# Transposing the attention probabilities as two row tiles of 64 queries in a neighborhood-attention and LSTM kernel

## The chip, the cores and the metric

The kernel runs on one core of one Trainium2 chip. The metric is the device time of one execution in microseconds; the kernel before takes 5090.39 us (median of 3 runs, 5090.05 to 5091.95).

## The reference

One layer over `x` of shape (8, 256, 64, 64), all in float32. It has two parts.

```
x = x + conv(layernorm over channels of x)      # local attention
t = tokens of x                                  # 8 x 4096 x 256
t = t + lstm(layernorm of t)                     # a recurrence over 4096 steps
```

The local attention cuts the image into blocks of 8 x 8 queries. Each block sees a window of 14 x 14 = 196 keys around it, in 8 heads of 32 channels:

```
attn = softmax(q * scale @ k.T + bias_y + bias_x, masked outside the image)   # 64 x 196 per block and head
out  = attn @ v                                                               # 64 x 32
out  = w_out @ out + b_out
```

The second part is a recurrence with three gates per step (sigmoid, tanh, sigmoid). The change doesn't touch it.

## The kernel before

The attention runs over 64 rows of blocks (8 images, 8 rows of blocks in each). A row has 512 tokens and is cut into 8 *units*: a unit is two neighboring blocks (`par` 0 and 1) times four heads. The queries of the two blocks lie on the two halves of the 128 partitions, so the probabilities of a unit are a tile of 128 queries x 4 heads x 196 keys (`probs`, four buffers).

Each engine has its program written out by hand, with semaphores between them. For a unit the steps are these, with their lines in the kernel before:

- `scores` (TensorE, L547): eight products into the two banks `S_BANK` and the one behind it, on quarters of the array: the rows by half of the channels, the columns by block.
- `largest` (VectorE, L900): the negated maximum of each query and head.
- `weigh` (ScalarE, L764): four exponentials with their sums.
- `invert_sums` (VectorE, L906), `divide_probs` (GpSimd, L1100).
- `turn_probs` (TensorE, L557): eight transposes of 128 queries x 98 keys into two banks, one for each half of the keys (`kh`).
- `keep_turned`: ScalarE copies the first bank to SBUF (L771), VectorE the second (L911); both write `p_t`.
- `weigh_values` (TensorE, L575): sixteen products of 98 keys x 32 channels with 64 queries, on four column pieces of the array. Its waits are for both copies.

The order on TensorE is the loop in `step`: in step u stand the scores of unit u, then the values of unit u-3, then the transposes of unit u-2. Between them stands work for other rows: means and variances (L435, L440), the spreading of a column (L447), projections of keys, values and queries two rows ahead (L486, L504), relative positions of the next row (L523, L527), and the output projection of the row before (L486). ScalarE and VectorE begin each step with the copy of the turned probabilities of unit u-3. ScalarE goes on with the exponentials of unit u, an evacuation of a projection (L727, L732), and the placing of queries (L754). VectorE goes on with the maximum, with other evacuations (L916, L924, L891) and the reciprocal.

A product in float32 is two instructions in the trace, a transpose is one. So a unit's scores are 16 instructions there (L547 x16), its values 32 (L575 x32) and its transposes 8 (L557 x8).

`wait_alone` and `await_alone` put a wait into an instruction of its own, which also counts up a semaphore that nobody waits for; `await_` and `wait_ge` leave it to the compiler whether a wait is carried by the next instruction.

Of the kernel before, what the change touches and what calls it, by code (L numbers as in the profile page):

```python
# [27 lines left out]
ACT = mybir.ActivationFunctionType  # L28
# [3 lines left out]
P = 128  # L32
# [5 lines left out]
HPG = HEADS // G  # L38
# [4 lines left out]
Q = BLK * BLK  # L43
KEYS = WIN * WIN
KH = KEYS // 2
# [6 lines left out]
BUFS = 4  # L52
UNITS = NB // 2 * G
# [22 lines left out]
def metaformer(nc, x, wq, wk, wv, wo, b_out, rel_y, rel_x, U, V, bias, ident_d, mean_d, onehot_d, mask_d, out):  # L76
    ctx = ExitStack()
    with ctx:
# [3 lines left out]
        def sem(name):  # L82
            return ctx.enter_context(nc.semaphore(name))
# [12 lines left out]
        def carve(*shape):  # L96
            n = 1
            for s in shape:
                n *= s
            v = arena[:, at[0]:at[0] + n]  # L100
            at[0] += n
            assert at[0] <= arena.shape[1], at[0]
            if len(shape) == 1:
                return v
            names = "abcde"[:len(shape)]
            return v.rearrange(f"p ({' '.join(names)}) -> p {' '.join(names)}", **dict(zip(names, shape)))
# [18 lines left out]
        ident = carve(P)  # L125
# [3 lines left out]
        k_st = carve(G, BAND)  # L129
        v_st = carve(TILES, C)  # L130
        probs = [carve(HPG, KEYS) for _ in range(BUFS)]
        p_t = [carve(2, HPG, P) for _ in range(2)]
        o_b = [carve(G, BAND) for _ in range(2)]
        tn_b = carve(G, BAND)
        xs = carve(BAND)
# [24 lines left out]
        ps = ctx.enter_context(nc.psum_tensor("ps", [P, 8, 512], F32))  # L160
        S_BANK, PT_BANK, O_BANK, STAT_BANK = 0, 2, 4, 5
# [23 lines left out]
        rc_ready, pn_ready = sem("rc_ready"), sem("pn_ready")  # L185
        pt_ready, pt0_evac, pt1_evac = sem("pt_ready"), sem("pt0_evac"), sem("pt1_evac")
# [20 lines left out]
        def count(n, per, more=0):  # L207

            return n[0] * (2 * per) + (n[1] * per + more)

        def par_count(n, per):

            return n[0] * per + ((n[1] // 2 + 1) * per)
# [4 lines left out]
        def await_(eng, s, value, last=None):  # L218

            if isinstance(value, int):  # L220
                value = value if last is None else min(value, last)
                if value <= 0:
                    return
            eng.wait_ge(s, value)

        def wait_alone(eng, s, value):

            eng.wait_ge(s, value)
            eng.sem_inc(passed, 1)

        def await_alone(eng, s, value, last=None):
            if isinstance(value, int):
                value = value if last is None else min(value, last)
                if value <= 0:
                    return
            wait_alone(eng, s, value)
# [193 lines left out]
        def _(pe):  # L430
# [119 lines left out]
                last.then_inc(s_ready, 1)  # L550

            def turn_probs(n, u):
                pe.wait_ge(pn_ready, count(n, UNITS, u + 1))
                for kh in range(2):
                    await_(pe, (pt0_evac, pt1_evac)[kh], count(n, UNITS, u))
                    for s in range(HPG):
                        last = nc.tensor.transpose(ps[0:KH, PT_BANK + kh, P * s:P * s + P],  # L557
                                                   probs[u % BUFS][:, s, KH * kh:KH * kh + KH], ident)
                    last.then_inc(pt_ready, 1)

            def weigh_values(n, u):

                duo, g = divmod(u, G)
                if u == 0:
                    pe.wait_ge(v_loaded[n[1] % 2], par_count(n, 16 * 2 * NB))
                pe.wait_ge(pt0_evac, count(n, UNITS, u + 1))
                pe.wait_ge(pt1_evac, count(n, UNITS, u + 1))
                if g == 0:
                    await_(pe, o_evac, count(n, DUOS, duo))
                for kh in range(2):  # L570
                    for par in range(2):
                        for j in range(HPG):
                            slot, h = 2 * (j % 2) + j // 2, HPG * g + j
                            lo = P * g + Q * par
                            last = mm(ps[D * j:D * j + D, O_BANK, lo:lo + Q],  # L575
                                      v_t[n[1] % 2][0:KH, 2 * duo + par, kh, D * h:D * h + D],
                                      p_t[u % 2][0:KH, kh, slot, Q * par:Q * par + Q],
                                      start=(kh == 0 and par == 0), stop=(kh == 1 and par == 1), skip_group_check=True)
                last.then_inc(o_ready, 1)

# [10 lines left out]
            def step(n):  # L591
                before, past, after, ahead, far = row(n, -1), row(n, -2), row(n, 1), row(n, 2), row(n, 3)
                for u in range(UNITS):
# [8 lines left out]
                    if u >= 3:  # L602
                        weigh_values(n, u - 3)
                    elif exists(before):
                        weigh_values(before, u + UNITS - 3)
# [22 lines left out]
                    if u >= 2:  # L628
                        turn_probs(n, u - 2)
                    elif exists(before):  # L630
                        turn_probs(before, u + UNITS - 2)
# [25 lines left out]
            all_rows(pe, step)  # L657
            end, past = (0, ROWS - 1), (0, ROWS - 2)
            weigh_values(end, UNITS - 3)
            turn_probs(end, UNITS - 2)  # L660
            mean2(past)
            weigh_values(end, UNITS - 2)
# [47 lines left out]
        def _(act):  # L710
            copy = nc.scalar.activation
# [56 lines left out]
            def keep_turned(n, u):  # L768
                await_(act, o_ready, count(n, UNITS, u - 1))
                act.wait_ge(pt_ready, count(n, 2 * UNITS, 2 * u + 1))  # L770
                copy(p_t[u % 2][0:KH, 0].rearrange("p l q -> p (l q)"), ps[0:KH, PT_BANK, :], ACT.Copy).then_inc(pt0_evac, 1)  # L771

            def step(n):
                before, past, after, ahead, far = row(n, -1), row(n, -2), row(n, 1), row(n, 2), row(n, 3)
                for u in range(UNITS):
                    if u >= 3:
                        keep_turned(n, u - 3)
                    elif exists(before):
                        keep_turned(before, u + UNITS - 3)
                    weigh(n, u)  # L780
                    if u in (0, 1) and exists(ahead):
                        keep_keys(ahead, u)
                    if u == 2 and exists(ahead):
                        keep_values(ahead, 0)
                        keep_values(ahead, 1)
                    if u == 3 and exists(ahead):
                        keep_queries(ahead, 0)
                        keep_queries(ahead, 1)
                    if u == 4:
                        if exists(far):  # L790
                            root1(far)
                        if exists(past):
                            root2(past)
                    if exists(after):
                        place_queries(after, u)
# [19 lines left out]
            for u in range(3):  # L815
                keep_turned(end, UNITS - 3 + u)
# [29 lines left out]
        def _(dve):  # L846
            tt, ts, stt, cp = (nc.vector.tensor_tensor, nc.vector.tensor_scalar, nc.vector.scalar_tensor_tensor,
                               nc.vector.tensor_copy)
# [59 lines left out]
            def keep_turned(n, u):  # L908
                await_(dve, o_ready, count(n, UNITS, u - 1))
                dve.wait_ge(pt_ready, count(n, 2 * UNITS, 2 * u + 2))  # L910
                cp(p_t[u % 2][0:KH, 1].rearrange("p l q -> p (l q)"), ps[0:KH, PT_BANK + 1, :]).then_inc(pt1_evac, 1)  # L911

            def keep_result(n, duo):
                await_(dve, y_ready, count(n, 2, -2))
# [11 lines left out]
            def step(n):  # L926
                before, past, after, far = row(n, -1), row(n, -2), row(n, 1), row(n, 3)
                for u in range(UNITS):
                    if u >= 3:
                        keep_turned(n, u - 3)  # L930
                    elif exists(before):
                        keep_turned(before, u + UNITS - 3)
# [41 lines left out]
            all_rows(dve, step)  # L974
            end, past = (0, ROWS - 1), (0, ROWS - 2)
            keep_turned(end, UNITS - 3)
            residual(past, 1)
            keep_result(end, 2)
# [289 lines left out]
```

## Time and profile before

| | before |
|---|---|
| median of 3 runs | 5090.39 us |
| the profiled execution, its time | 5089.95 us |
| its span, first to last instruction | 5088.1 us |
| mean granted TensorE clock, as a share of 2.4 GHz | 0.933 |
| PE busy | 4645.4 us (91%) |
| PEld (weight loads, beside PE) busy | 3662.9 us (72%) |
| ACT busy | 2886.5 us (57%) |
| DVE busy | 2519.4 us (50%) |
| POOL busy | 1670.5 us (33%) |

PE is TensorE, ACT ScalarE, DVE VectorE, POOL GpSimd. The attention part takes about the first 3300 us, the recurrence the rest. The chain of waits is followed back from the last instruction; a share of it for a line is time in which nothing else could have gone on. A busy engine that is not on this chain costs nothing. [...]

### The profile page before, as it was taken

Reading aid. Unit: us, or ns where it says so; the run is one execution under the profiler, and the core shown is the slowest. Engines: PE = TensorE matmul, PEld = TensorE weight load, DVE = VectorE, ACT = ScalarE, POOL = GpSimd, SP = SyncE. Lnnn points to the kernel's source line nnn. Section 1 sums busy time; section 2 is a strip of 40 time slices with the busy share of each in tenths; the row PEclk is TensorE's granted clock in tenths of the full one; section 3 lists DMA queues with packets and bytes.
Section 4 is the critical chain, followed back from the end, with each engine's and each line's share of the span. In section 5 each row is a group of like instructions: output and inputs, shape, how many; then the busy total and the mean of one; then the engine's idle time right before and its main releaser. Section 6 shows DMA issues by size and latency. Waiting matters only on the chain.

```text
span 5088.1 us, 145911 instructions
## 1 busy us (share of the span) xinstructions
PE 4645.4 (91%) x55808; PEld 3662.9 (72%) x55808; DVE 2519.4 (50%) x4046; ACT 2886.5 (57%) x8057; POOL 1670.5 (33%) x1046
## 2 busy tenths in 40 slices
PE   6899999999999999999999999879999999999998
PEld 3566666666666666666666666569999999999998
DVE  2555555555555555555555555533444444444443
ACT  3666666666666666666666666734444444444443
POOL 2434343434343434343443434310122222222221
PEclk8989898989898989899898989989999999999999
DMA  4444444444444444444444444440102210220200
GB/s 127 114 108 118 109 114 113 111 116 108 118 109 114 112 114 109 116 111 115 111 115 111 115 107 117 110 153 0 66 0 99 99 58 41 99 99 0 99 33 33
DMA packets 737432, 486.10 MB, mean 96 GB/s; under 512 B 548858, under 2 KB 683002, under 8 KB 733308
## 3 DMA queue, kind: packets, MB, share of 16 engines
q1 hardware_dynamic: 737020, 479.59, 33.7%
q8 instruction: 383, 6.28, 0.5%
q14 instruction: 29, 0.24, 0.0%
HBM read 310.92 MB, written 168.57 MB: 94 GB/s over the span
## 4 chain that ended last, share of the span: by engine, by line
PE 75%; issue 8%; DVE 8%; ACT 7%; POOL 1%; DVEq 0%; ACTq 0%; DMA 0%; SPq 0%; POOLq 0%
PE ps L486 17%; PE ps L695 15%; PE ps L688 12%; PE ps L575 6%; PE ps L557 6%; PE ps L547 5%; PE ps L504 5%; DVE arena L1005 3%; ACT arena L754 3%; PE ps L523 3%; PE ps L435 2%; PE ps L527 2%; PE ps L447 1%; PE ps L440 1%; ACT arena L764 1%
## 5 line engine op out<-in xcount | busy, mean ns | idle before, releaser
L1100 POOL TENSOR_TENSOR arena<-arena 128x784 f32<-128x784 f32 x512 | 764.3, 1493 | 1767.7 <-DVE arena L906 1767.5
L764 ACT ACTIVATE arena<-ps,arena 128x196 f32<-128x196 f32 x2048 | 841.3, 422 | 685.3 <-DVE arena L900 684.5
L831 ACT ACTIVATE arena<-ps,gate_bias 128x128 f32<-128x128 f32 x1824 | 571.0, 364 | 801.6 <-PE ps L695 801.6
L695 PE MATMUL ps<-arena 128*128 128x128 f32 x7296 | 872.1, 276 | 54.9 <-DVE arena L1011 53.0
L486 PE MATMUL ps<-arena 128*128 128x512 f32 x1536 | 905.1, 727 | 3.7 <-DVE arena L874 2.8
L695 PEld LDWEIGHTS ps<-arena 128*128 128x128 f32 x7296 | 839.0, 192 | 69.0 <-DVE arena L1011 66.9
L688 PE MATMUL ps<-arena 128*128 128x128 f32 x7296 | 867.0, 276 | 11.2 <-POOL arena L1140 11.2
L688 PEld LDWEIGHTS ps<-arena 128*128 128x128 f32 x7296 | 841.6, 192 | 11.6 <-issue 11.6
L911 DVE COPY arena<-ps 98x512 f32<-98x512 f32 x512 | 353.9, 691 | 579.8 <-PE ps L557 575.9
L575 PE MATMUL ps<-arena 98*32 98x64 f32 x16384 | 361.3, 233 | 284.2 <-DVE arena L911 143.6
L575 PEld LDWEIGHTS ps<-arena 98*32 98x32 f32 x16384 | 277.2, 116 | 465.5 <-issue 411.6
L557 PEld LDWEIGHTS ps<-arena 128*98 128x98 f32 x4096 | 465.9, 130 | 192.0 <-issue 178.0
L754 ACT ACTIVATE arena<-arena 32x512 f32<-32x512 f32 x512 | 578.2, 1129 | 9.5
L486 PEld LDWEIGHTS ps<-arena 128*128 128x128 f32 x1536 | 334.5, 234 | 339.0 <-issue 317.4
L1140 POOL COPY arena<-arena 128x1024 f32<-128x1024 f32 x76 | 150.1, 1975 | 1270.8 <-PE ps L695 1258.0
L900 DVE TENSOR_REDUCE arena<-ps 128x4 f32<-128x784 f32 x512 | 498.3, 973 | 100.5 <-PE ps L547 95.1
L557 PE MATMUL ps<-arena 128*98 128x128 f32 x4096 | 538.4, 275 | 0.0
L1003 DVE TENSOR_TENSOR arena<-arena 128x256 f32<-128x256 f32 x304 | 136.2, 448 | 803.3 <-ACT arena L831 803.3
L547 PE MATMUL ps<-arena 64*64 64x196 f32 x8192 | 498.9, 362 | 13.4 <-ACT arena L764 8.9
L891 DVE TENSOR_TENSOR arena<-ps,arena 32x512 f32<-32x512 f32 x512 | 351.9, 687 | 173.1 <-PE ps L527 161.1
L764 ACT ACTIVATION_READ_ACCUMULATOR arena<-ps,arena 128x1 f32 x2048 | 414.4, 202 | 0.0
L906 DVE RECIPROCAL arena<-arena 128x4 f32<-128x4 f32 x512 | 89.8, 175 | 584.8 <-ACT arena L764 582.8
(60 smaller groups left out, 4702.2 us busy)
## 6 DMA issues: line engine op xcount, KB each, us to landing
arena<-v_scratch SPq DMA_DIRECT2D x1024, 98.0 KB
arena<-in_x SPq DMA_DIRECT2D x128, 512.0 KB, 4.3
arena<-k_scratch SPq DMA_DIRECT2D x256, 225.5 KB, 3.9
arena<-tn_scratch SPq DMA_DIRECT2D x9, 4096.0 KB, 21.4
k_scratch<-arena SPq DMA_DIRECT2D x64, 512.0 KB, 3.6
v_scratch<-arena SPq DMA_DIRECT2D x64, 512.0 KB, 4.7
t_scratch<-arena SPq DMA_DIRECT2D x256, 128.0 KB, 4.2
tn_scratch<-arena SPq DMA_DIRECT2D x256, 128.0 KB, 3.3
```

The source lines that it names most:

```text
L486: last = mm(ps[:, bank, :], w[:, kt, m * P:(m + 1) * P], rhs(kt), start=(kt == 0), stop=(kt == G - 1))
L547: last = mm(ps[Q * par:Q * par + Q, S_BANK + hl, 256 * a:256 * a + KEYS], q_a[n[1] % 2][dims, pair, i, Q * hl:Q * hl + Q], keys_of(k_line[ ...
L557: last = nc.tensor.transpose(ps[0:KH, PT_BANK + kh, P * s:P * s + P], probs[u % BUFS][:, s, KH * kh:KH * kh + KH], ident)
L575: last = mm(ps[D * j:D * j + D, O_BANK, lo:lo + Q], v_t[n[1] % 2][0:KH, 2 * duo + par, kh, D * h:D * h + D], p_t[u % 2][0:KH, kh, slot, Q ...
L688: mm(ps[:, 3 * (r % 2) + k, COLS * m:COLS * m + COLS], w_u[:, k, kt, P * m:P * m + P], src[:, kt, :], start=(m == 0 and kt == 0), stop=Fal ...
L695: last = mm(ps[:, 3 * (r % 2) + k, COLS * m:COLS * m + COLS], w_h[:, k, kt, P * m:P * m + P], prev[:, kt, :], start=False, stop=(m == G - ...
L754: copy(dst.rearrange("p (x o) q -> p o x q", o=2), q_b[n[1] % 2][lo:lo + D, g, :].rearrange("p (o q x) -> p o x q", q=Q, o=2), ACT.Copy)\
L764: last = copy(probs[u % BUFS][:, s, :], ps[:, S_BANK + s // 2, 256 * (s % 2):256 * (s % 2) + KEYS], ACT.Exp, bias=nmx[u % BUFS][:, s:s + 1 ...
L831: last = nc.scalar.activation(gate[k][:, COLS * m:COLS * m + COLS], ps[:, 3 * (r % 2) + k, COLS * m:COLS * m + COLS], GATES[k], bias=gate_ ...
L900: nc.vector.tensor_reduce(nmx[u % BUFS], s, AX_X, ALU.max, negate=True).then_inc(mx_ready, 1)
L911: cp(p_t[u % 2][0:KH, 1].rearrange("p l q -> p (l q)"), ps[0:KH, PT_BANK + 1, :]).then_inc(pt1_evac, 1)
L1100: nc.gpsimd.tensor_tensor(probs[u % BUFS], probs[u % BUFS], rc[u % BUFS].unsqueeze(2).to_broadcast([P, HPG, KEYS]), ALU.mult)\
```

## The change

Each half of the 128 queries (each block, `par`) is now transposed by itself: 64 partitions of `probs` against the matching 64 x 64 corner of the identity. A unit has sixteen transposes of 64 x 98 in place of eight of 128 x 98. They alternate between the two halves of the rows of the array, and a bank now holds one block with both halves of its keys, where it held both blocks with one half. `p_t` has its indices in the new order; the copies move the same number of elements, 98 x 512 each. All three waits of `turn_probs` now stand ahead of the first transpose, and both banks are handed on by the last pair of transposes.

```diff
-        p_t = [carve(2, HPG, P) for _ in range(2)]
+        p_t = [carve(2, 2, HPG, Q) for _ in range(2)]
...
             def turn_probs(n, u):
-                pe.wait_ge(pn_ready, count(n, UNITS, u + 1))
+                wait_alone(pe, pn_ready, count(n, UNITS, u + 1))
+                await_alone(pe, pt0_evac, count(n, UNITS, u))
+                await_alone(pe, pt1_evac, count(n, UNITS, u))
                 for kh in range(2):
-                    await_(pe, (pt0_evac, pt1_evac)[kh], count(n, UNITS, u))
                     for s in range(HPG):
-                        last = nc.tensor.transpose(ps[0:KH, PT_BANK + kh, P * s:P * s + P],
-                                                   probs[u % BUFS][:, s, KH * kh:KH * kh + KH], ident)
-                    last.then_inc(pt_ready, 1)
+                        for par in range(2):
+                            rows = slice(Q * par, Q * par + Q)
+                            lo = Q * (HPG * kh + s)
+                            last = nc.tensor.transpose(ps[0:KH, PT_BANK + par, lo:lo + Q],
+                                                       probs[u % BUFS][rows, s, KH * kh:KH * kh + KH], ident[rows, rows])
+                            if kh == 1 and s == HPG - 1:
+                                last.then_inc(pt_ready, 1)
...
             def weigh_values(n, u):
...
-                                      p_t[u % 2][0:KH, kh, slot, Q * par:Q * par + Q],
+                                      p_t[u % 2][0:KH, par, kh, slot, :],
```

On TensorE, in step 0 of a row, the order before runs from the mean and the projection of keys (L435, L486) through the values of unit 5 (L575) to the transposes of unit 6 (L557) and the scores of unit 1 (L547):

```order
L435 MATMUL ps<-arena 128x512 [waits xn_ready,xs1_ready]
L486 MATMUL ps<-arena 128x512 [waits r_evac,xn_ready]
L486 MATMUL ps<-arena 128x512
L575 MATMUL ps<-arena 32x64 [waits pt1_evac,pt0_evac]
L575 MATMUL ps<-arena 32x64 x15
L557 MATMUL ps<-arena 98x128 [waits pt0_evac,pn_ready]
L557 MATMUL ps<-arena 98x128 x3
L557 MATMUL ps<-arena 98x128 [waits pt1_evac]
L557 MATMUL ps<-arena 98x128 x3
L547 MATMUL ps<-arena 64x196 [waits p_ready]
```

The same place with the change, where the transposes are L561 and the values L580:

```order
L435 MATMUL ps<-arena 128x512 [waits xn_ready,xs1_ready]
L486 MATMUL ps<-arena 128x512 [waits r_evac,xn_ready]
L486 MATMUL ps<-arena 128x512
L580 MATMUL ps<-arena 32x64 [waits pt1_evac,pt0_evac]
L580 MATMUL ps<-arena 32x64 x15
L561 MATMUL ps<-arena 98x64 [waits pn_ready,pt0_evac,pt1_evac]
L561 MATMUL ps<-arena 98x64 x15
L547 MATMUL ps<-arena 64x196 [waits p_ready]
```

No other work moved: the transposes keep their place, twice as many of half the width, and the wait for the second bank moved from the fifth transpose to the first.

## Rows read from the trace of the kernel before

**Rows 1.** The page's chain that ended last, shares by line.

```profile
PE ps L486 17%; PE ps L695 15%; PE ps L688 12%; PE ps L575 6%; PE ps L557 6%; PE ps L547 5%; PE ps L504 5%; DVE arena L1005 3%; ACT arena L754 3%; PE ps L523 3%; PE ps L435 2%; PE ps L527 2%; PE ps L447 1%; PE ps L440 1%; ACT arena L764 1%
```

**Rows 2.** Waits from 300 to 3300 us: us in total, times, longest us.

```profile
PE ps L575 <- DVE arena L911: 141.6, 83, 2.5
...
PE ps L575 <- ACT arena L771: 104.6, 121, 1.1
...
PE ps L547 <- ACT arena L764: 5.4, 6, 1.4
```

**Rows 3.** The chain through one row: start us, us, what.

```profile
1575.63 3.67 PE ps L504 x16
...
1595.05 0.49 ACT arena L771
...
1595.65 1.08 PE ps L575 x32
...
1600.65 0.87 PE ps L557 x8
...
1608.72 0.70 DVE arena L911
...
1610.30 3.59 PE ps L486 x4
1613.89 0.87 PE ps L557 x8
...
1616.64 1.72 PE ps L486 x4
...
1618.94 1.01 PE ps L557 x8
1619.95 0.82 PE ps L547 x16
...
1624.35 0.89 PE ps L557 x8
...
1626.92 3.67 PE ps L504 x16
...
1632.45 0.49 ACT arena L771
...
1637.31 0.87 PE ps L557 x8
```

**Rows 4.** Stretches: length, busy of PE, PEld, DVE, ACT, POOL; clock; DMA share, GB/s.

```profile
148.10:195.80 47.70, 42.70 (x637) 29.02 (x632) 25.04 (x41) 33.14 (x91) 17.53 (x12) 0.96 0.40 111
195.80:244.40 48.60, 43.94 (x651) 30.22 (x644) 27.50 (x45) 33.59 (x92) 20.64 (x14) 0.96 0.47 119
1575.60:1626.90 51.30, 46.74 (x648) 31.60 (x645) 28.00 (x45) 33.30 (x92) 20.64 (x14) 0.90 0.46 114
...
1593.15:1599.98 6.83, 5.88 (x56) 3.54 (x56) 3.29 (x7) 6.41 (x15) 1.25 (x2) 0.50 0.33 97
1610.22:1613.63 3.41, 3.41 (x12) 1.38 (x5) 1.46 (x3) 2.86 (x9) 1.15 (x1) 0.50 0.02 5
```

**Rows 5.** Groups by line, 300 to 3300 us: busy us, mean ns | idle before.

```profile
L557 PEld LDWEIGHTS ps<-arena 128*98 128x98 f32 x3781 | 429.9, 130 | 180.1 <-issue 167.5 <-POOL arena L1100 0.2
...
L440 PEld LDWEIGHTS ps<-arena 128*128 128x128 f32 x928 | 108.0, 191 | 5.4
```

**Rows 6.** Timeline of weight loads: start, busy us, engine, line, operation, out<-in, count.

```profile
1567.75 0.17 PEld L557 LDWEIGHTS ps<-arena 128*98 128x98 f32 x2
...
1590.33 0.52 PEld L440 LDWEIGHTS ps<-arena 128*128 128x128 f32 x4
```

**Rows 7.** Timeline of ScalarE and VectorE ahead of unit 7's values.

```profile
1572.48 0.61 ACT L727 ACTIVATE arena<-ps 128x512 f32<-128x512 f32 x1
...
1573.11 1.15 ACT L754 ACTIVATE arena<-arena 32x512 f32<-32x512 f32 x1
...
1574.14 0.69 DVE L911 COPY arena<-ps 98x512 f32<-98x512 f32 x1 [1.33 <-PE ps L557]
1574.28 0.60 ACT L771 ACTIVATE arena<-ps 98x512 f32<-98x512 f32 x1
```

More of the change, by code:

```diff
@@ L770, in keep_turned @@
                 act.wait_ge(pt_ready, count(n, 2 * UNITS, 2 * u + 1))
-                copy(p_t[u % 2][0:KH, 0].rearrange("p l q -> p (l q)"), ps[0:KH, PT_BANK, :], ACT.Copy).then_inc(pt0_evac, 1)
+                copy(p_t[u % 2][0:KH, 0].rearrange("p h l q -> p (h l q)"), ps[0:KH, PT_BANK, :], ACT.Copy).then_inc(pt0_evac, 1)
             def step(n):
@@ L910, in keep_turned @@
                 dve.wait_ge(pt_ready, count(n, 2 * UNITS, 2 * u + 2))
-                cp(p_t[u % 2][0:KH, 1].rearrange("p l q -> p (l q)"), ps[0:KH, PT_BANK + 1, :]).then_inc(pt1_evac, 1)
+                cp(p_t[u % 2][0:KH, 1].rearrange("p h l q -> p (h l q)"), ps[0:KH, PT_BANK + 1, :]).then_inc(pt1_evac, 1)
             def keep_result(n, duo):
```

## The prediction

> **What bounds the kernel now.** I read the chain of work that ended last first. By line it is nearly all TensorE: the projections (L486), then the recurrence that follows the attention part (L695, L688), with the transposes of L557 at 6% [rows 1]. The change touches only the attention part, so I then asked who keeps TensorE waiting there: in 3000 us of it TensorE waits for the copies of the turned probabilities, 141.6 us for VectorE's (L911) and 104.6 us for ScalarE's (L771), and practically never for the exponentials (5.4 us) [rows 2]. The stage is therefore TensorE's own work plus a few stalls, and a transpose is worth its time only where it stands on the chain.
>
> The chain of one row of blocks shows where that is [rows 3]. It runs from one run of L504 (1575.63) to the next (1626.92) and on into the next row. Five of a row's eight groups of transposes stand on it: in the order of one row they belong to units 3 (1600.65), 5 (1613.89), 6 (1618.94), 7 (1624.35) and 1 (1637.31). Those of units 2, 4 and 0 are missing: there the chain is on ScalarE or VectorE, and TensorE ends the transposes while it waits for a copy that hangs behind other work of that engine (ScalarE's L771 at 1595.05, VectorE's L911 at 1608.72, L771 at 1632.45). Making those three shorter only lengthens the wait behind them.
>
> Last I looked at the granted clock. A settled row is 51.3 us at a mean clock of 0.90, and in it stand two stretches at 0.50: one of 6.83 us and one of 3.41 us, each behind one of the two long stalls. Two early rows, which end before this pattern has set in, take 47.7 and 48.6 us at 0.96 [rows 4]. So the clock is worth several us per row, more than the transposes, and this is where I am least sure.
>
> **What the change does, and the price.** Eight transposes of 128 queries become sixteen of 64, alternating between the two halves of the rows, each half with its own bank. They gain only if the two halves run side by side.
>
> *Side by side?* The scores (L547) already use such halves. Sixteen instructions of 196 columns end in 0.82 us [rows 3]. One after another, at L486's rate (0.43 us for 512 columns, from 1.72 us for four), they would need 16 x 0.165 = 2.6 us; so about three of their four pieces of the array run at once, and they too write the same partitions of two banks. I take full overlap of two.
>
> *Streaming.* 64 columns at L486's rate are 64/512 x 0.43 = 0.054 us a pair, and eight pairs are 0.43 us.
>
> *Weight load.* One load of 98 columns lasts 0.130 us, but the two at 1567.75 last together 0.17: the second starts about 0.045 us after the first [rows 5, 6]. That is shorter than the 0.054 us that a pair streams, so the loads stay hidden. The upper bound is an ordinary load, L440's: one of 128 columns lasts 0.191 us and four last 0.52, so they follow each other every (0.52 - 0.19)/3 = 0.11 us [rows 5, 6], or 0.084 us for 98. I take 0.045, since it is the same instruction with the same columns. [...]
>
> *Change of layout.* Unit 6's transposes directly follow L575, which uses the array in column pieces; they cost 1.01 us where those behind an L486 cost 0.87 [rows 3]. So entering a new division of the array costs 0.14 us: the array runs empty and the first weight load lies open. Before, seven groups of eight stood behind work of the full array and did not pay this; now all eight do. The change back, ahead of the scores, is paid before and after alike.
>
> So a group costs 0.14 + 0.43 + 0.01 (the second half of the last pair) = 0.58 us. Against 0.87 that is 0.29 less, against 1.01 it is 0.43 less.
>
> *The copies.* They move as many elements as before, in the same order of addresses. But bank 0 used to be ready after half of the transposes; now both banks are ready at the end. ScalarE's copy so starts up to 0.4 us later relative to the start of the group, and both engines start together. After unit 7 this decides: ScalarE goes from the exponentials through L727 (1572.48) and L754 (1573.11) to L771, which ends at 1574.88, 0.05 us behind VectorE's copy (1574.14 + 0.69) [rows 7]. ScalarE doesn't wait for the transposes there, it comes late by itself. So unit 7's 0.29 us buys nothing; I enter it at zero. For units 1, 3, 5 the copies have 2 us and more of other TensorE work ahead of their reader. Unit 6's copies hang on the end of the transposes, which comes earlier.
>
> *Waits.* Three waits now stand alone ahead of each group, against one alone and two on instructions. All three are long fulfilled there (the values of unit u-1 have just waited for the same copies), and TensorE's queue holds the L486, L504 or L440 meanwhile. Behind L575 the cover is thin; I enter 0, at most 0.15 us for unit 6. L575 reads its moving data in runs of 64 as before: nothing.
>
> Sum per row: 3 x 0.29 + 0.43 = 1.30 us. Over 63 rows (the first has little ahead of it) 82 us.
>
> *Clock.* In a settled row the stretches at half clock cost: the first covers the chain from 1595.65 to its end at 1599.98, 4.33 us, half of it lost, 2.17 us; the second is covered with work, 1.7 us lost (L486 takes 3.59 us there and 1.72 elsewhere). Both stalls stay, and each grows by 0.29 us, so I expect both stretches to stay. But a shorter row shifts against them. If the first came to lie wholly over work it would cost 3.4 us, 1.25 more; if it were missing, 2.17 less. I take 0.25 us per row given back, nearer to no change, since the same stalls call it; 63 x 0.25 = 16 us.
>
> Forecast: 82 - 16 = 66 us less. The profiled execution took 5089.95 us (span 5088.1), 0.44 below the median of 5090.39, so the median should come to 5024 us, 1.3% less.
>
> **Rivals.**
> *The low clock takes it all back.* The settled rows repeat with the same stretches in the same places. If each row loses at the half clock what it gains, the pitch stays where it is: at most 1.25 us more can go into the first stretch, almost exactly the 1.30 us. Then only some five early rows gain, 7 us: 5083 us. For it speaks how regular the rows are; against it that the gain is as large as the whole margin. 0.11.
> *The load sets the pace.* A pair at 0.084 us: 0.09 for emptying, 8 x 0.084, and the last stream 0.05 make 0.82 us: 0.05 less for units 1, 3 and 5, 0.19 less for unit 6, 0.34 per row, 21 us: 5069 us. The 0.045 us above speak against it. 0.07. [...]
> *No empty array between full width and two halves of the rows.* Then 0.14 us fewer for units 1, 3 and 5: 26 us more, 4998 us. No row shows this change of layout, every other one pays. 0.10.
> *The halves run one after the other* (slower). If transposes don't overlap as L547 does, a pair is 2 x 0.054 = 0.107 us and a group 0.14 + 0.86 = 1.00 us: 0.13 more for units 1, 3, 5 and 7, nothing for 6, 0.52 per row: 5123 us. It decides from (0.87 - 0.14)/8 = 0.091 us per pair on. L547's overlap speaks against it. 0.05.
> *A third stretch at half clock*, at the shorter wait before unit 0's copy (1632.45), which also grows by 0.29 us: 1.7 lost, 1.3 gained, 25 us in all: 5115 us. No row shows one there. 0.03.
>
> **How the numbers follow.** Forecast 0.64, the rivals as given. The forecast's own range is 4965 to 5065: the low end has one first stretch missing in three rows (63 x 2.17/3 = 46 us) and part of the give-back gone, the high end gives 0.9 us per row back. With the two rivals of 4998 and 5069 inside, 4965 to 5075 holds 0.81. Faster by over 0.2% (about what a measurement of this kernel can tell from no change) are the forecast and those two: 0.81; within it the first rival, 0.11; slower the last two, 0.08.
>
> **What would show it.** Sixteen transposes behind an L486 in about 0.58 us on the chain, about 0.14 us of it before they get going; pairs about 0.055 us apart; the same pieces of ScalarE and VectorE ahead of the three stalls; L771 ahead of unit 7's values. A pair at 0.08 or 0.11 us shows the second or fourth rival. A row of 51.3 us again at about 0.90, with groups of 0.58 us, shows the first. The mean clock of the attention part says whether the give-back is right: I expect 0.89 to 0.91. A row well under 49 us would prove the clock term wrong.

## The result and the profile after

The changed kernel takes 5190.80 us (median of 4 runs, 5188.93 to 5192.01), the kernel before 5091.17 us beside it (4 runs, 5090.05 to 5093.09): a ratio of 1.0193, 95% interval 1.0178 to 1.0209. It is 1.9% slower, where 1.3% faster was forecast. The profiled execution has a span of 5190.2 us at a mean clock of 0.920. TensorE is busy 121 us less than before, as wanted, and idle all the more:

```profile
PE 4524.2 (87%) x59904; PEld 3493.2 (67%) x59904; DVE 2518.3 (49%) x4046; ACT 2897.3 (56%) x8057; POOL 1671.8 (32%) x1046
```

The page's chain of waits, from which the prediction started [rows 1], is of no use after the change: it breaks off in the attention part, and its shares by engine add up to 37%:

```profile
PE 29%; DVE 5%; ACT 2%; issue 1%; POOL 0%; DMA 0%; SPq 0%; ACTq 0%; DVEq 0%; POOLq 0%
```

The waits answer better. Of the kernel after, TensorE's, from 300 to 3300 us (total, times, longest):

```profile
PE ps L580 <- ACT arena L776: 202.0, 226, 2.0
PE ps L580 <- DVE arena L916: 152.1, 56, 2.7
PE ps L547 <- issue: 104.1, 27, 4.3
```

The first two are those of [rows 2] with new line numbers: the copies are waited for 108 us longer in sum (354.1 against 246.2). The third is new. "Issue" means that no other engine, as far as the profile shows, holds the instruction back; it strikes the scores (L547) 27 times, 3.9 us each. Before the change the same line of the view came to 1.0 us in all. The timeline of TensorE shows where (start, busy us, out<-in, count, idle time before):

```profile
1547.14 0.69 PE L580 MATMUL ps<-arena 98*32 98x64 f32 x32 [2.71 <-DVE arena L916]
1547.77 1.98 PE L486 MATMUL ps<-arena 128*128 128x512 f32 x4
1549.68 0.65 PE L561 MATMUL ps<-arena 64*98 64x64 f32 x16
1554.00 1.59 PE L547 MATMUL ps<-arena 64*64 64x196 f32 x16 [3.66 <-issue]
1555.51 2.07 PE L435 MATMUL ps<-arena 128*128 128x512 f32 x2
1557.38 2.85 PE L486 MATMUL ps<-arena 128*128 128x512 f32 x4
1560.16 0.65 PE L580 MATMUL ps<-arena 98*32 98x64 f32 x32
1560.82 0.66 PE L561 MATMUL ps<-arena 64*98 64x64 f32 x16
1561.40 0.89 PE L547 MATMUL ps<-arena 64*64 64x196 f32 x16
...
1567.59 0.65 PE L580 MATMUL ps<-arena 98*32 98x64 f32 x32 [0.24 <-ACT arena L776]
```

TensorE stands still between unit 5's transposes and the next row's first scores, in every second row. After the stall it runs at its lower level for a while (granted clock 0.50 from 1554.0 to 1557.4 us; scores 1.59 us, where those at 1561.40 take 0.89). The rows alternate so: measured from one L504 to the next, and averaged over 57 settled rows, 50.3 and 55.4 us, 52.76 in the mean, against 51.20 before. 1.56 us for 64 rows is 100 us, which is the whole difference. Two such rows, as windows (columns as in [rows 4]):

```profile
2147.50:2203.00 55.50, 45.25 (x727) 29.14 (x719) 27.88 (x45) 33.55 (x92) 20.65 (x14) 0.88 0.41 105
2203.00:2253.20 50.20, 43.92 (x716) 28.27 (x708) 27.78 (x45) 33.49 (x92) 20.67 (x14) 0.90 0.45 115
```

Every second row is a sign of a loop: TensorE's program for the settled rows is a loop of two rows per pass (`all_rows`, L242), and it ends exactly there, behind step 7, whose last work is L486 and the transposes of unit 5. For L242 the profile shows the loop's own instructions in TensorE's queue (ns min/median/max, start). The kernel after, all passes, then the pass of the timeline above:

```profile
L242 PEldq COMPARE_BRANCH  x28: 83/3384/3925, 386.1 to 3242.9; - x28
...
L242 PEldq COMPARE_BRANCH  x1: 3325/3325/3325, 1549.8 to 1549.8; - x1
```

The kernel before, all passes, then the pass behind the projection at 1507.83:

```profile
L242 PEldq COMPARE_BRANCH  x28: 83/3475/3925, 381.5 to 3146.3; - x28
...
L242 PEldq COMPARE_BRANCH  x1: 3485/3485/3485, 1507.9 to 1507.9; - x1
```

The branches of the same loop on the other four engines, in the kernel after:

```profile
L242 ACTq COMPARE_BRANCH  x28: 40/45/45, 384.5 to 3241.4; - x28
...
L242 DVEq COMPARE_BRANCH  x28: 50/56/72, 386.3 to 3243.1; - x28
...
L242 POOLq COMPARE_BRANCH  x28: 40/45/45, 386.4 to 3243.2; - x28
...
L242 SPq COMPARE_BRANCH  x28: 40/45/54, 390.5 to 3247.5; - x28
```

Each kernel has 28 of these instructions on TensorE, one at the end of each pass. The first 27, behind which another pass follows, last 3.3 to 3.9 us before and after; the last one (at 3242.9 us after, at 3146.3 before), behind which the loop is over, lasts the 83 ns that the lines give as the shortest. On the other four engines all 28 last 40 to 72 ns. What differs is when it starts: before, at 1507.9, 0.1 us behind the start of the projection, so that the projection and the eight transposes ran while the branch was on its way; after, at 1549.8, 2.0 us behind that start, when the projection is over and the first transpose has begun.

### The profile page after: what moved, and what is told of

Its sections match the earlier page's. It is cut to its first block and busy times, and to the rows that moved or that the text cites. A ratio compares the mean times of both kernels' runs of the same rounds, so it can differ in the third digit from the quotient of the medians.

```text
span 5190.2 us, 155126 instructions
## 1 busy us (share of the span) xinstructions
PE 4524.2 (87%) x59904; PEld 3493.2 (67%) x59904; DVE 2518.3 (49%) x4046; ACT 2897.3 (56%) x8057; POOL 1671.8 (32%) x1046
## 5 line engine op out<-in xcount | busy, mean ns | idle before, releaser
L486 PE MATMUL ps<-arena 128*128 128x512 f32 x1536 | 898.3, 723 | 3.7 <-DVE arena L879 2.8
L580 PE MATMUL ps<-arena 98*32 98x64 f32 x16384 | 365.4, 234 | 393.1 <-ACT arena L776 219.7
L580 PEld LDWEIGHTS ps<-arena 98*32 98x32 f32 x16384 | 279.7, 117 | 562.8 <-issue 497.7
L547 PE MATMUL ps<-arena 64*64 64x196 f32 x8192 | 483.8, 353 | 121.7 <-issue 104.4
L486 PEld LDWEIGHTS ps<-arena 128*128 128x128 f32 x1536 | 325.8, 227 | 341.1 <-issue 320.6
L561 PEld LDWEIGHTS ps<-arena 64*98 64x98 f32 x8192 | 284.5, 132 | 298.0 <-issue 289.6
L776 ACT ACTIVATE arena<-ps 98x512 f32<-98x512 f32 x512 | 299.3, 585 | 184.2 <-PE ps L561 180.4
L547 PEld LDWEIGHTS ps<-arena 64*64 64x64 f32 x8192 | 277.3, 139 | 181.9 <-issue 128.2
```

What stands on the lines that cost most here:

```text
L486: last = mm(ps[:, bank, :], w[:, kt, m * P:(m + 1) * P], rhs(kt), start=(kt == 0), stop=(kt == G - 1))
L547: last = mm(ps[Q * par:Q * par + Q, S_BANK + hl, 256 * a:256 * a + KEYS], q_a[n[1] % 2][dims, pair, i, Q * hl:Q * hl + Q], keys_of(k_line[ ...
L580: last = mm(ps[D * j:D * j + D, O_BANK, lo:lo + Q], v_t[n[1] % 2][0:KH, 2 * duo + par, kh, D * h:D * h + D], p_t[u % 2][0:KH, par, kh, slo ...
```

## The experiments

**Theory 1**: the branch at the end of TensorE's loop lost its cover. Sixteen transposes are twice as many instructions; the theory is that TensorE's sequencer gets only so far ahead of the array and, with sixteen pairs of load and matmul in the way, begins the branch 1.9 us later (2.0 us behind the start of the projection in place of 0.1), with less work left to cover it. **Theory 2**: data come late, the scores wait for keys, queries or a bank. **Theory 3**: it is the waits that now stand alone, or the new order of the indices.

*e1: four rows per pass, 14 loop ends in place of 28.*

```diff
-            all_rows(pe, step)
+            for n in range(4):
+                step((0, n))
+            with pe.Fori(0, (ROWS - 8) // 4) as quad:
+                for n in range(4):
+                    step((quad * 2 + 2, n))
+            for n in range(4):
+                step((ROWS // 2 - 2, n))
```

> The change, with TensorE's loop over four rows per pass in place of two: 14 ends of the loop in place of 28, all else equal. Theory 1 (the branch at the loop's end, 3.3 us in the trace of the change, has lost its cover, and costs an odd row 55.4 us where an even one takes 50.3): half of the stalls go, 14 x 5.1 = 71 us, 5120 us. Theory 2 (the scores of the next row's unit 0 wait for their data, keys or placed queries, that come late): nothing goes, 5190 us, and the wait stands in every second row as before.

Measured 5115.49 us, ratio 1.0047 (1.0029 to 1.0065): half the ends, and some three quarters of the loss is gone. The wait halves with them:

```profile
PE ps L547 <- issue: 52.0, 20, 4.4
```

*e4: the change, but unit 5 keeps its eight transposes of 128 (and its old place in `p_t`). e10: the mirror, only unit 5 in the new form. e9: all units in the old form, only the lone waits and the new order of indices stay.*

```diff
             def turn_probs(n, u):
...
+                if u in (5,):
+                    for kh in range(2):
+                        for s in range(HPG):
+                            last = nc.tensor.transpose(ps[0:KH, PT_BANK + kh, P * s:P * s + P],
+                                                       probs[u % BUFS][:, s, KH * kh:KH * kh + KH], ident)
+                        last.then_inc(pt_ready, 1)
+                    return
```

(e10 has `(0, 1, 2, 3, 4, 6, 7)` there, e9 all eight.)

> The change, but unit 5's transposes, which stand ahead of the loop's end, in the old form: 8 of 128 queries in place of 16 of 64; all other units in the new form. Theory 1, with the reason that 32 entries do not fit into the queue behind the projection and the sequencer so reaches the branch 1.6 us later: it reaches it early again, the stall of 3.7 us shrinks to about 1, 5100 to 5120 us. If instead only the shorter cover counts (the projection at full clock), the stall stays at 3 us or more: 5165 to 5190 us. Theory 2: 5190 us.

Measured 5067.07 us, 0.9950 (0.9936 to 0.9964): better than expected, and faster than the kernel before.

> The mirror of e4: all units transposed in the old form, only unit 5, ahead of the loop's end, in the new form. Theory 1 (16 transposes don't fit into the queue behind the projection, the sequencer waits until the first of them starts, and only then issues the branch): the stall of some 4 us is back in every second row, 28 x 4 to 5 us, 5200 to 5230 us. If the shorter cover alone counted, 0.3 us per pass: about 5100 us.

Measured 5206.18 us, 1.0231 (1.0212 to 1.0249). One group of sixteen transposes per row brings the whole loss, and e10 shows best why. From its timeline, and the branch in its queue:

```profile
1547.48 3.68 PE L486 MATMUL ps<-arena 128*128 128x512 f32 x4
1551.09 0.66 PE L568 MATMUL ps<-arena 64*98 64x64 f32 x16
1555.89 0.93 PE L547 MATMUL ps<-arena 64*64 64x196 f32 x8 [4.14 <-issue]
```
```profile
L242 PEldq COMPARE_BRANCH  x1: 3867/3867/3867, 1551.2 to 1551.2; - x1
```

Here the projection takes 3.68 us at the lower clock, as long as before, and would cover the branch. But the branch starts only at 1551.2, behind the first transpose. It is the start that decides, not the length of the cover. Nor is it the sequencer's own pace: in every pass of the kernel after and of e10 the branch starts 0.11 us behind the first transpose, whether the projection ahead of it takes 1.9 or 3.6 us. In these two kernels the branch waits for the array.

> Of the change only the three waits that stand alone ahead of each group, and the index order of the copies; all units transposed in the old form, 8 of 128 queries. Theory 3 (the lone waits make TensorE's sequencer late at the loop's end): most of the loss appears, 5150 us or more. Theory 1: the waits take the sequencer some 0.3 us, the branch stays covered: 5088 to 5105 us.

Measured 5057.62 us, 0.9931 (0.9914 to 0.9947). The waits and the order of indices cost nothing; the kernel is 34 us faster than before, although its branch has a median of 4.5 us at its end. Theory 3 falls. Why it gains is open; its mean row has 6.0 us at half clock, that of the kernel before 10.2.

*e2 and e3: the end of TensorE's loop moved to the middle of step 3, behind the projection of queries (eight matmuls, 3.7 us); e2 with the change, e3 the kernel before.*

```diff
-            all_rows(pe, step)
+            cut = 7
...
+            with pe.Fori(2, ROWS // 2 - 2) as half:
+                step((half, 0), cut)
+                step((half, 1))
+                step((half, 2), 0, cut)
```

> The change, with TensorE's loop of two rows cut at another place: its end stands behind the projection of queries in step 3 (3.4 us of queued products) and no longer behind unit 5's transposes. Theory 1: the branch is covered by the products, all 28 stalls go, 28 x 5.1 = 143 us, 5048 us, rows of 50.3 us all alike. Theory 2: the wait ahead of unit 0's scores stays, 5190 us.

Measured 5183.02 us, 1.0185 (1.0167 to 1.0204): missed.

> The kernel before with the same new place of the loop's end. Theory 1: the branch (3.5 us in its trace too) was already covered there, by the output projection at half clock and unit 5's transposes, so nothing moves: 5085 to 5095 us. If the old place cost the kernel before something as well, it gets faster, by up to some tens of us; then part of what e2 gains is not the change's.

Measured 5107.08 us, 1.0024 (1.0012 to 1.0037), 12 us above what was expected. The stall went along to the transposes behind the queries. In e2, its wait and its branch:

```profile
PE ps L561 <- issue: 92.0, 54, 2.8
```
```profile
L676 PEldq COMPARE_BRANCH  x28: 83/4389/4839, 406.4 to 3250.1; - x28
```

The branch of e3:

```profile
L671 PEldq COMPARE_BRANCH  x28: 83/5832/6255, 406.3 to 3181.8; - x28
```

The branch is longer at this place (median 4.4 us, in e3 5.8 us and up to 6.3) and still not covered. The 54 waits are two in each pass: one of 1.2 us in the mean where the branch ends, and one of 2.2 us amid the sixteen transposes, where TensorE's queue stands still a second time. SP's loads of values run at the time (two of 98 KB are issued during the branch that starts at 1563.9 us in e2); that they hold the branch back was not tested.

*e7: TensorE's program written out for all 64 rows, no loop. e8: the same for the kernel before.*

```diff
-            all_rows(pe, step)
+            for n in range(ROWS):
+                step((0, n))
```

> The change, with TensorE's program for all 64 rows written out, so without any branch in the attention part. Theory 1: what the branches cost the change is gone, all rows take what its even rows take, 50.3 us: 28 x 5.1 = 143 us less than the change, about 5047 us. That is then also what the transposes themselves are worth, against the kernel before. If the code of so long a program came late as well, or if the stall were a wait for data, 5100 us or more.

Measured 5030.55 us, 0.9876 (0.9860 to 0.9893). The stall ahead of the scores is gone. Theory 2 falls with it: the data come as they did.

> The kernel before, TensorE's program written out in the same way. Theory 1: its branches (3.5 us each) were covered, nothing moves, 5085 to 5095 us. If they cost something there too, it gets faster, and the gap to e7 is smaller than 44 us.

Measured 5029.15 us, 0.9875 (0.9859 to 0.9892): missed by 56 us at least. The kernel before also gains 62 us without its loop, and so without loops the change is worth nothing. Two questions follow: where the cheaper transposes go, and what the loop cost the kernel before.

*Where the cheaper transposes go: f1 to f4.* **Theory 4**: without the branches the half clock takes back what the transposes gain. Into e7 (f1), e8 (f2), the change (f3) and the kernel before (f4) go seven products per row that nobody reads, of 256 columns, three ahead of unit 2's transposes and four ahead of unit 4's, ahead of the two long stalls behind which the clock falls (to 0.50 for 6.83 and 3.41 us [rows 4]). Everything else is computed as before. (f2 and f4 also get a wait for the first bank's copy that stands alone ahead of these products; f1 and f3 have it already.)

```diff
                 await_alone(pe, pt1_evac, count(n, UNITS, u))
+                for i in range({2: 3, 4: 4}.get(u, 0)):
+                    mm(ps[:, PT_BANK, 0:C], mean_w, w_o[:, i % G, :], start=True, stop=True)
```

> The change with TensorE's program written out (as e7), plus products that nobody reads in the two long stalls of a row: three of 256 columns ahead of unit 2's transposes, four ahead of unit 4's, 0.43 us each, into a bank that the transposes then overwrite. They lie where TensorE waits anyway. Theory 4 (without the branches, the half clock took back what the transposes gain): the clock of the attention part rises from 0.91 to nearly 1, a row falls from 50.1 to 46 to 47 us, 5031 - 60 x 3.8 = 4800 to 4840 us. If the clock stays low, or the products stand in the way: 5020 us or more.

Measured 4932.34 us, 0.9688 (0.9672 to 0.9704), 92 us above what was expected and still the fastest kernel of this study.

> The kernel before, written out (as e8), with the same products in the same places. Theory 4: its row falls to 47.4 us, 5029 - 60 x 2.7 = 4870 us, and the gap to f1 is what the transposes save with the clock out of the way, 1.3 us a row by the prediction's sum, 75 us. If f1 and f2 end alike, it was not the clock: the prediction's 1.3 us per row were not on the path.

Measured 5019.62 us, 0.9858 (0.9841 to 0.9874), 150 us above: both were expected to drop further. The difference between the two, 87 us or 1.4 us per row, is a little more than the 75 us expected. It is not the worth of the transposes alone, as the products cost the kernel before something too: its rows without any half clock take 49.16 us in f2, while the twenty rows of e8 that still have 3.4 us of it take 48.67. Why they gain 98 us in f1 and only 10 in f2 was not separated further. The windows from 300 to 3100 us of e7, e8, f1 and f2, in this order:

```profile
300.00:3100.00 2800.00, 2439.09 (x39574) 1589.43 (x39573) 1557.89 (x2460) 1872.86 (x5139) 1153.60 (x782) 0.91 0.46 115
```
```profile
300.00:3100.00 2800.00, 2560.50 (x36052) 1746.69 (x36051) 1557.52 (x2464) 1865.49 (x5151) 1153.82 (x783) 0.92 0.45 115
```
```profile
300.00:3100.00 2800.00, 2519.52 (x41799) 1691.00 (x41797) 1605.34 (x2546) 1949.40 (x5321) 1183.55 (x804) 0.99 0.47 119
```
```profile
300.00:3100.00 2800.00, 2600.67 (x36851) 1836.02 (x36850) 1550.92 (x2464) 1885.83 (x5153) 1155.53 (x785) 0.98 0.45 115
```

Divide TensorE's idle time (2800 less PE busy) by the rows in the stretch (55.9, 55.9, 57.8 and 56.0, from mean rows of 50.12, 50.06, 48.47 and 50.01 us). Without the products the change lets TensorE idle 6.46 us per row in place of 4.28: 2.17 more, as much as its busy time fell. With the products, and the clock at 0.98 and 0.99, it is 4.86 against 3.56: 1.30 more. Most of the time goes into waits for the copies, 337.8 us in e7 and 249.0 in e8 by the first two lines of each. From 300 to 3300 us (the trace names no releaser for the second long wait of a row here and calls it "issue"; by its place and length it is that for VectorE's copy):

```profile
PE ps L580 <- ACT arena L777: 186.6, 233, 1.9
PE ps L580 <- issue: 151.2, 64, 2.6
...
PE ps L547 <- ACT arena L760: 21.3, 19, 1.2
```
```profile
PE ps L575 <- issue: 134.5, 59, 2.3
PE ps L575 <- ACT arena L772: 114.5, 149, 1.6
```

In f1 the wait for ScalarE's copy is 114.3 us, and that for its placing of queries 67.0 us (f2: 57.9 and 52.0): with the clock high (0.99, f2: 0.98), the two longest waits are for ScalarE.

> The change with its loop of two rows, plus the products. Theory 1 and 4 together: rows as in f1, and 28 branches of 3.4 us and 0.6 us of waits behind them, with nothing left to do after 0.5 us: 28 x 3.7 = 104 us over f1.

Measured 5061.47 us, 0.9939 (0.9923 to 0.9956): 129 us over f1, so the loop still costs the change most of the 160 us between it and e7.

> The kernel before with its loop, plus the products. Theory 1: with the projection at full clock (1.7 us in place of 3.6) and 0.9 us of transposes, some 1.5 us of the branch lie open: 28 x 1.5 = 42 us over f2. If the branch were covered whatever the clock: as f2.

Measured 5181.21 us, 1.0173 (1.0156 to 1.0190): 162 us over f2, missed by far. Its timeline, and its queue (the branch, the first wait of the new pass, the register instruction behind it):

```profile
1543.58 1.98 PE L486 MATMUL ps<-arena 128*128 128x512 f32 x4
1545.40 1.04 PE L561 MATMUL ps<-arena 128*98 128x128 f32 x8
1550.58 0.93 PE L547 MATMUL ps<-arena 64*64 64x196 f32 x8 [4.14 <-issue]
```
```profile
L242 PEldq COMPARE_BRANCH  x1: 3366/3366/3366, 1543.5 to 1543.5; - x1
...
L229 PEldq EVENT_SEMAPHORE  x4: 51/51/51, 1547.1 to 1550.5; - x4
...
L228 PEldq FUSED_REGOPS  x1: 37/37/37, 1550.1 to 1550.1; - x1
```

The branch starts early and is over at 1546.9. But behind the first instructions of the new pass the queue stands still a second time, for 2.9 us (2.8 to 3.7 in the 27 passes), and the transfers show one packet of 0.02 MB on the queue of instructions in that time. In the kernel after, the same two instructions are 0.15 us apart. The second stop of e2 looks the same: 2.5 to 3.3 us, with one such packet in each pass. So the second stop may be a wait for this packet; that is a reading, not tested by shifting the code.

*What the loop cost the kernel before: e6, and e11 for the version of e4.* Both have the loop of e1.

> The kernel before with TensorE's loop over four rows per pass, so 14 loop ends in the attention part rather than 28. The kernel before, written out without a loop, was 62 us faster, though its branches lay under the output projection. Theory: the loop's ends hold every row in the pattern with three stretches of 3.41 us at half clock (57 of 57 rows; written out, 20 of 57 rows had only one, and were 2.1 us shorter). Then rows without an end at their start can leave the pattern: 5050 to 5075 us, and rows with a single stretch appear. Rival: the written-out program gains for another reason, its waits and addresses as constants in place of registers, in every row alike; four rows per pass keep the registers, so 5085 to 5095 us and three stretches in every row.

Measured 5045.57 us, 0.9909 (0.9893 to 0.9925), runs from 5034.91 to 5063.60. With two rows per pass each of the 57 settled rows has 10.2 us at half clock [rows 4]. With four, 19 of 57 rows have 3.4 us and take 49.1 us; written out, 20 of 57 do and take 48.7. Fewer ends so let rows leave the slow pattern, also where the ends are covered. But the ends alone don't hold the rows in it: in e9, with 28 of them, 32 of 57 rows have 3.4 us. The rival, registers in place of constants in every row, falls.

> The change with unit 5 in its old form (5067 us) and TensorE's loop over four rows per pass. Theory: with eight transposes ahead of the branch it starts early and is covered, so fewer ends bring only what the half clock gives back when the rows leave their pattern: 5035 to 5060 us. Rival: part of the branch was still exposed in that kernel, which would show as TensorE waiting ahead of unit 0's scores: then each of 14 ends saved brings over 2 us, under 5035 us.

Measured 5098.90 us, 1.0011 (1.0002 to 1.0020): missed, and slower than e4 with twice as many ends. The branch is longer than in e4 (median 4.8 against 3.7 us) and the mean row has 9.3 us at half clock (e4 8.6). The branches of e11, then those of e4:

```profile
L673 PEldq COMPARE_BRANCH  x14: 79/4756/5251, 489.0 to 3151.1; - x14
```
```profile
L242 PEldq COMPARE_BRANCH  x28: 82/3720/3897, 386.2 to 3120.5; - x28
```

TensorE's waits for "issue" say where most of the time goes (the first two lines are of e11, the last of e4):

```profile
PE ps L547 <- issue: 33.1, 14, 3.7
PE ps L568 <- issue: 17.5, 15, 2.1
...
PE ps L547 <- issue: 21.8, 22, 2.1
```

That is 50.6 us against 21.8, or 29 of the 32 us between the two. So the rival holds in part: the branch lies open ahead of unit 0's scores, in e4 for 1.0 us a time and in e11 for 2.4. A second stall, of 1.0 to 1.6 us, stands at transposes (L568) in the middle of a pass, some 150 us behind the branch. What makes the branch longer was not tested.

## Why the prediction was wrong

**The step that failed** stands under *Waits*: "TensorE's queue holds the L486, L504 or L440 meanwhile ... I enter 0, at most 0.15 us for unit 6." It looked at what stands behind the new waits for units whose work follows in the same pass. The waits themselves do cost nothing (e9). But for unit 5 the next thing in the queue is the loop's end, and the prediction never names it, nor does a rival. Its price lay in the trace of before: 27 branches of 3.5 us at L242, covered by the projection. The step counted the sixteen instructions by their time on the array, 0.4 us, and not by their number in the queue. When the branch began, before, the projection's four matmuls and eight transposes were not done, each with its weight load: 24 instructions, or 26 where the values were not quite over. After, the sixteen transposes were not done, 32 instructions with their loads, in each of the 27 passes, and in e10 as well. With the projection they make 40, and with so many ahead of it the branch never began; so the projection's had to run first. That a full queue holds the branch back is an estimate from these counts; no run has a number of transposes between eight and sixteen there. 27 stalls of 3.9 us are 104 us; that rows without one became 0.9 us shorter, and those with one have 13.7 us at half clock in place of 10.2, nearly cancel (100 us in all).

**Right: the price of the transposes.** In e7 a pair follows the next every 56 ns, nearly the forecast 54, so the load stays hidden. From the instruction ahead to the scores behind, a group takes 1.106 us behind an L435 against 1.396 in e8, and 0.734 against 1.160 behind the values: 0.29 and 0.43 us less, as forecast. The change of layout shows as well: an L435 is followed after 523 ns, not 429. Why it costs this (the prediction names an empty array and an open weight load) no run separates. That the 0.29 is met to the hundredth is partly luck: behind an L435 the change of layout costs 0.09 us in place of 0.14, and the transposes save 0.38 us in place of 0.43. So three rivals fall: the load that sets the pace, no empty array, and halves one after the other. The first of them has a pair every 84 ns, after the loads of L440. The 56 ns decide against it for these transposes, though a single load lasts 132 ns in the kernel after:

```profile
L561 PEld LDWEIGHTS ps<-arena 64*98 64x98 f32 x7280 | 251.4, 132 | 269.6 <-issue 262.4
```

**Right in size only where the clock is out of the way.** 82 us were forecast ahead of the clock; f1 against f2 gives 87, of which up to 34 us are the rest of half clock in f2 (1.74 us per row against 0.66, worth half), and some the cost of the products. So it is partly luck that the two figures are close. Compared in rows without any half clock it is 48.07 against 49.16 us, 1.09 per row or 69 us, where the forecast has 1.30.

**Mis-sized: the clock's give-back.** The step "I take 0.25 us per row given back, nearer to no change" should have been all of it: e7 and e8 differ by 1.4 us. The prediction let the stalls grow by what units 2, 4, 0 and 7 gain, 4 x 0.29 = 1.16 us of idle time per row; f1 and f2 show 1.30, but e7 and e8 2.17. So the rival *the low clock takes it all back* describes what is left once the loop is gone, though not by its path (a row held at 51.2 us; e7's mean is 50.12). Half clock alone explains little, 8.56 us per row in e7 against 7.84 in e8; the rest came as longer waits for the copies, which shrink with the products, from 337.8 us (e7) to 163.4 (f1) and from 249.0 (e8) to 90.5 (f2). Which work at half clock delays the copies wasn't separated.

**Met for another reason**: the mean clock of the attention part is 0.89 as expected, but with the new stall in it; and a *third stretch* at half clock, or a longer second one, exists in every second row, but behind the new stall and not where that rival put it. Unit 7's worth of nothing held too: its values still wait for ScalarE's copy last (1567.59).

**What the long branches go with.** Into each of the 27 long branches, before and after, falls one packet on the queue of instructions, of 16 KB (6.80 MB in 415 packets in the kernel after), 0.9 to 1.6 us behind the start of the branch, and the branch ends 2.3 to 2.9 us later; in the longer branches of e3, of e11 and in 22 of the 27 of e9 two such packets fall. That the branch waits for its packet is a reading of these times; no run tests it. Written out (e7) the program has 374 of them, the kernel after 415. The one in the branch at 1549.8 (window 1549 to 1552 us), and all of the kernel after:

```profile
q8 instruction: 1, 0.02, 2.0%
...
q8 instruction: 415, 6.80, 0.5%
```

## What to carry to other kernels

Before adding instructions to an engine with a loop, find the loop's own branch in its queue, see which work covers it, and count the instructions that stand between: here eight transposes more ahead of it moved its start from 0.1 to 2.0 us behind that of the projection, though their own work became shorter. Time saved ahead of a wait for another engine was here mostly a longer wait (6.46 us of TensorE's idle time per row in e7, 4.28 in e8), with the mean clock at 0.91 in place of 0.92. Measure such a change also with the loop written out and with the clock held up, so that its own worth is seen (what holds the clock up can cost something itself, as in f2); here both together gave the best kernel (f1, 0.9688 of the time before).

## What the runs showed of the hardware

- The branch that ends a pass of TensorE's loop lasts 3.3 to 3.9 us in the kernels before and after where another pass follows (27 of 28; L242 in PEldq), and 83 ns where none does; up to 5.3 us in e11 (L673) and up to 6.3 us in e3 (L671). On the other four engines the branches of L242 last 40 to 72 ns. Behind TensorE's a second stop came in every pass of e2 (2.5 to 3.3 us) and of f4 (2.8 to 3.7 us).
- TensorE's queue came to the branch with 24 instructions unfinished ahead of it (before, 0.1 us behind the start of the projection) and with 32 (after and e10, 0.11 us behind the first transpose), but not with the 40 that the projection and sixteen transposes would have been.
- Transposes of 64 x 98 on the two halves of the rows ran side by side in e7, a pair every 56 ns; those of 128 x 98 in e8 followed each other every 109 ns (764 ns for seven steps).
- Products that nobody reads made the changed kernel faster, by 98 us from e7 to f1 and by 129 us from the change to f3, at a mean clock of 0.99 in place of 0.91 (e7, f1). To the kernel before they gave 10 us without its loop (e8 to f2), and with it they cost 90 us (f4).
